# Two transformer layers on eight cores: the order of the first microseconds, of the first scores and value pieces, and of the last head and the output

## The chip, the cores and the metric

The kernel runs on all 8 cores of one Trainium2 chip, two dies of four cores. Each core works on its own two rows of the batch (a row is 256 tokens of 128 features) and the cores exchange nothing. Every core runs the same program. The time is device microseconds of the slowest core, and a kernel's time is the median of its runs. The engines of a core run beside each other, each through its own list of instructions in order, and wait for each other by semaphores: TensorE (PE) multiplies and transposes into the eight PSUM banks, VectorE (DVE), ScalarE (ACT) and GpSimd (POOL) compute, SyncE (SP) issues transfers.

## What is computed

Two layers, each of an attention-like part and a feed-forward part. Shift, scale and gate of each part come from a condition per row.

```python
mod = (silu(c) @ wmod)                      # per layer: shift, scale, gate for each of two parts
gate = sign(gate) * max(|gate|, 0.25)

h = layernorm(x) * (1 + scale) + shift      # layer 0, part 1 (SCAN)
g = sigmoid(h . Wg + bg)                    # one gate a token
H[t] = (1 - g[t]) * H[t-1] + g[t] * h[t]    # over the 256 tokens
x = x + gate * (H @ Wout.T + bout)

h = layernorm(x) * (1 + scale) + shift      # layer 0, part 2 (CHOOSE)
pick = argmax over 64 of (h @ m1 @ m2 + mb) # in each of 8 groups
x = x + gate * (relu(h . w1[pick]) . w2[pick] + b2)

h = layernorm(x) * (1 + scale) + shift      # layer 1, part 1 (ATTEND), 16 heads of 64
q, k = rotary(h @ wq.T), rotary(h @ wk.T);  v = h @ wv.T
x = x + gate * (softmax(causal(q k.T / 8)) v @ wo.T)

h = layernorm(x) * (1 + scale) + shift      # layer 1, part 2 (GELU)
x = x + gate * (gelu(h @ U1 @ V1 + b1) @ U2 @ V2 + b2)
```

All of it is in float32, apart from the masks of the choice, which are bfloat16.

## The kernel before

Tokens stand in tiles of 128, two to a row, four to a core. Each engine's program is written out by hand in one order, with `wait_ge` on named semaphores. Nothing is planned or reordered by a scheduler, so the order in the source is the order on each engine. An instruction that waits holds all that stand behind it on its engine. The names of the four parts are SCAN, CHOOSE, ATTEND and GELU; rows are 0 and 1, and `last_row` is 1.

*The beginning.* SP issues row 0 of x, the first piece of `wmod`, row 1 of x and then all weights. ACT issues `cT`, `wg`, `bg` and `bout`; POOL `ident` and `woutT`. While they land, PE runs fillers (`keep_warm`, L864): 128x512 bfloat16 products of a constant whose results nobody reads. DVE finds the statistics of row 0 (`find_stats`, L309), POOL 1/sqrt (L588), DVE normalises (`xn`, L327), PE transposes (`to_d_major`, L869), and DVE's `modulate` (L335) makes `hT`, for which it also needs the modulation products (L848). Then PE's `find_z` (L888) makes the scan's gate. It waits for `hT`, `wg` and `bg`. ACT takes two sigmoids (L719, L722), DVE the gated input (L396) and the scan (L401), and PE's `scan_out` (L898) adds the output product to a bank in which `scan_bias` (L892, which waits for `bout`) has laid the bias. Between them on PE stands the product of m1 and m2 (L966).

*Attention.* A unit is a pair of heads; there are 16 units, `UNITS`, eight a row. For each, PE projects q and k (`project`, L1051), DVE shuffles and multiplies (L460, L463), POOL multiplies and adds (L641, L650; for unit 0 DVE adds, L470), PE forms scores (L1067), DVE the masked row maxima (L479, L481), ACT the exps (`exps`, L783, L785), DVE the inverse of the sums (L490, L492), PE transposes the probabilities and the inverse (`turn`, L1079, L1084), ACT copies them to SBUF (`turned_to_sbuf`, L776), PE weighs the values (`weigh`, L1099), DVE scales (`scale_heads`, L508), and PE multiplies by `wo` (`project_out`, L1125). The values of row 0 that units 0 to 3 need come from two products of 512 columns (`first_v`, L1037), one for each tile, into the banks `FIRST_V_BANKS`, copied by ACT (`first_v_out`, L802). The scores of unit 1 go to banks 3 and 2. Row 1's feed-forward product of CHOOSE (`feed_out`, L946) stands among these.

*The end.* Behind the last unit stand `up` (L1021), ACT's gelus (L831) and `down` (L1029) for each row, then DVE's last addition (L571) and the output transfer (L294).

## Time and profile before

| | us |
|---|---|
| median of 3 runs | 125.18 (125.13 to 125.64) |
| the profiled execution | 125.64 |
| its span, on its slowest core (4) | 123.8 |
| spans of the eight cores | 121.7 to 123.8 |

| engine | busy us | share of the span |
|---|---|---|
| PE | 113.9 | 92% |
| DVE | 86.9 | 70% |
| ACT | 70.3 | 57% |
| POOL | 63.8 | 52% |

The span goes from the first to the last instruction on a core, and the profiled execution's own time holds that of its slowest core and what lies around it. Busy shares are means over stages with different limits. A row of the timeline gives start, duration, engine, source line, operation, what is written and read, the count where several are merged, and in brackets how long the engine had stood idle before it and what ended that. A float32 product appears as two matmuls in the records. In the chain of waits, each piece is what released the next.

### The profile page before, as it was taken

Reading aid. Unit: us, or ns where it says so; the run is one execution under the profiler, and the core shown is the slowest. Engines: PE = TensorE matmul, PEld = TensorE weight load, DVE = VectorE, ACT = ScalarE, POOL = GpSimd, SP = SyncE. Lnnn points to the kernel's source line nnn. Section 1 sums busy time; section 2 is a strip of 40 time slices with the busy share of each in tenths; the row PEclk is TensorE's granted clock in tenths of the full one; section 3 lists DMA queues with packets and bytes.
Section 4 is the critical chain, followed back from the end, with each engine's and each line's share of the span. In section 5 each row is a group of like instructions: output and inputs, shape, how many; then the busy total and the mean of one; then the engine's idle time right before and its main releaser. Section 6 shows DMA issues by size and latency. Waiting matters only on the chain.

```text
span 123.8 us, 2508 instructions; the slowest of 8 cores (121.7 to 123.8 us)
## 1 busy us (share of the span) xinstructions
PE 113.9 (92%) x761; PEld 83.6 (68%) x762; DVE 86.9 (70%) x348; ACT 70.3 (57%) x219; POOL 63.8 (52%) x68
## 2 busy tenths in 40 slices
PE   5998989998999699899999999999999998989891
PEld 1454666764685396676786787687678666678890
DVE  6544878656699969896778669869768796744411
ACT  3224180564135726956955865775695594995350
POOL 4234170352446983788497866498489572000400
DMA  3598999200000000000000000000000000000011
GB/s 77 95 236 151 279 351 330 105 5 0 0 0 0 3 0 5 0 0 5 0 0 5 0 0 0 5 0 3 3 0 0 5 0 0 0 0 8 0 42 42
DMA packets 3741, 5.44 MB, mean 44 GB/s; under 512 B 1134, under 2 KB 2671, under 8 KB 3728
## 3 DMA queue, kind: packets, MB, share of 16 engines
q1 hardware_dynamic: 3086, 5.02, 13.0%
q10 hardware_dynamic: 578, 0.13, 1.7%
q0 software_dynamic: 64, 0.13, 0.5%
q8 instruction: 6, 0.10, 0.3%
q14 instruction: 7, 0.06, 0.1%
HBM read 5.02 MB, written 0.26 MB: 43 GB/s over the span
## 4 chain that ended last, share of the span: by engine, by line
PE 73%; DVE 10%; ACT 5%; DMA 5%; issue 3%; SPq 1%; POOL 1%; DVEq 0%; ACTq 0%
PE bank L1051 10%; PE bank L1099 9%; PE bank L1067 9%; PE bank L1079 7%; PE bank L1037 6%; PE bank L1125 6%; DMA x<-in_x_dram 5%; PE bank L946 3%; PE bank L922 3%; PE bank L1084 3%; PE bank L1029 2%; PE bank L869 2%; PE bank L907 2%; PE bank L917 2%; ACT turned L776 1%
## 5 line engine op out<-in xcount | busy, mean ns | idle before, releaser
L641 POOL TENSOR_TENSOR rope_b<-rope_s,rope_tab 128x512 f32<-128x512 f32 x16 | 20.4, 1273 | 16.5 <-DVE rope_s L460 14.4
L650 POOL TENSOR_TENSOR qk<-rope_a,rope_b 128x512 f32<-128x512 f32 x15 | 19.1, 1276 | 1.2
L588 POOL TENSOR_TENSOR rstd<-var_eps,minus_half 128x2 f32<-128x2 f32 x8 | 5.9, 742 | 25.6 <-DVE var_eps L320 25.5
L776 ACT ACTIVATE turned<-bank 128x512 f32<-128x512 f32 x32 | 17.4, 595 | 2.2 <-PE bank L1084 2.0
L1051 PE MATMUL bank<-hT,w_attn 128*128 128x256 f32 x64 | 16.5, 381 | 0.0
L1067 PE MATMUL bank<-qk 64*128 64x128 f32 (+1 forms) x128 | 14.8, 350 | 1.2 <-ACT val L802 1.2
L785 ACT ACTIVATE probs<-bank,nmax 128x256 f32<-128x256 f32 x32 | 15.4, 481 | 0.0
L481 DVE CUSTOM_DVE_ANT_0 bank<-bank,causal 128x256 f32<-128x256 f32 x32 | 14.9, 466 | 0.0
L1099 PE MATMUL bank<-turned,val 128*64 128x256 f32 (+1 forms) x128 | 13.9, 338 | 0.8 <-ACT turned L776 0.8
L783 ACT ACTIVATE probs<-bank,nmax 128x128 f32<-128x128 f32 x32 | 11.8, 368 | 3.1 <-DVE nmax L481 3.1
L1099 PEld LDWEIGHTS bank<-turned,val 128*64 128x64 f32 x128 | 8.0, 136 | 8.1 <-issue 5.9
L1079 PE MATMUL bank<-ident,probs 128*128 128x128 f32 x96 | 13.1, 273 | 0.0
L1067 PEld LDWEIGHTS bank<-qk 64*128 64x128 f32 x128 | 8.4, 186 | 6.7 <-issue 3.8
L797 ACT ACTIVATE val<-bank 128x256 f32<-128x256 f32 x12 | 4.6, 382 | 14.5 <-PE bank L1037 14.5
L1051 PEld LDWEIGHTS bank<-hT,w_attn 128*128 128x128 f32 x64 | 11.1, 190 | 1.5 <-issue 0.5
L460 DVE STREAM_SHUFFLE rope_s<-bank 128x512 f32<-128x512 f32 x16 | 11.7, 729 | 0.0
L1079 PEld LDWEIGHTS bank<-ident,probs 128*128 128x128 f32 x96 | 11.0, 141 | 0.1
L479 DVE CUSTOM_DVE_ANT_0 bank<-bank,causal 128x128 f32<-128x128 f32 x32 | 9.5, 297 | 2.1 <-PE bank L1067 1.9
L463 DVE TENSOR_TENSOR rope_a<-bank,rope_tab 128x512 f32<-128x512 f32 x16 | 10.8, 674 | 0.0
L1037 PE MATMUL bank<-w_attn,hT 128*128 128x256 f32 (+1 forms) x28 | 10.5, 458 | 0.0
L508 DVE TENSOR_TENSOR oT<-bank,turned 128x256 f32<-128x256 f32 x16 | 6.7, 420 | 2.4 <-PE bank L1099 2.4
L460 DVE LOAD_MASK_SELECT rope_s<-bank x16 | 0.2, 14 | 11.4 <-PE bank L1051 11.2
(119 smaller groups left out, 223.5 us busy)
## 6 DMA issues: line engine op xcount, KB each, us to landing
w_attn<-in_w_attn_dram SPq DMA_DIRECT2D x3, 512.0 KB, 6.8
wmod<-in_wmod_dram SPq DMA_DIRECT2D x4, 192.0 KB, 7.1
w<-in_w_dram SPq DMA_DIRECT2D x2, 256.0 KB, 7.7
rope_tab<-in_rope_dram SPq DMA_DIRECT2D x1, 512.0 KB, 8.0
woT<-in_woT_dram SPq DMA_DIRECT2D x1, 512.0 KB, 9.2
x<-in_x_dram SPq DMA_DIRECT2D x2, 128.0 KB, 4.3
out_dram<-x SPq DMA_DIRECT2D x2, 128.0 KB, 1.7
m_bias<-in_m_bias_dram SPq DMA_DIRECT2D x1, 130.0 KB
```

What stands on the lines that cost most here:

```text
L460: dve.stream_shuffle(rope_s[:, u % 2, :], project_bank(u)[:, :], SWAP).then_inc(swapped, 1)
L481: dve.tensor_tensor_reduce(s[:, P:3 * P], s[:, P:3 * P], causal[:, :], -1.0, FAR, ALU.add, ALU.min, nmax[:, h % 4, 1:2]).then_inc(nmax_don ...
L641: pool.tensor_tensor(rope_b[:, u % 2, :], rope_s[:, u % 2, :], rope_tab[:, 2:4, :].rearrange("p a t -> p (a t)"), ALU.mult)\
L650: pool.tensor_tensor(qk[:, u % QK_DEPTH, :], rope_a[:, u % 2, :], rope_b[:, u % 2, :], ALU.add)\
L776: act.activation(turned[:, h % 4, :], turn_bank(u, side)[:, :], ACT.Copy).then_inc(turned_out, 1)
L783: act.activation(probs[:, h % 4, 0:P], s[:, 0:P], ACT.Exp, bias=nmax[:, h % 4, 0:1], scale=-1.0, accum_out=rsum[:, h % 4, 0:1])
L785: act.activation(probs[:, h % 4, P:3 * P], s[:, P:3 * P], ACT.Exp, bias=nmax[:, h % 4, 1:2], scale=-1.0, accum_out=rsum[:, h % 4, 1:2]).th ...
L1037: return pe.matmul(psum, hT[:, r, tok], w_attn[:, 2, cols], start=True, stop=True)
L1051: last = pe.matmul(project_bank(u)[:, i * T:(i + 1) * T], w_attn[:, i, cols], hT[:, r, :], start=True, stop=True)
L1067: last = pe.matmul(score_bank(h)[:, at], pair[:, queries], pair[:, keys], start=True, stop=True)
L1079: pe.transpose(turn_bank(u, side)[:, cols], probs[:, h % 4, cols], ident[:, :])
L1099: last = pe.matmul(weigh_bank(u)[side, kt * P:T], val[:, t, kt, head * DH:(head + 1) * DH], turned[:, h % 4, 2 * kt * P:(2 + kt) * P], sta ...
```

## The change

Four things are edited; the sums computed are the same.

1. *The first microseconds.* PE runs nine fillers ahead instead of eight. The transposes of row 0 stand ahead of the first gate products, and the fillers between them and behind them, three in all, become one behind the gate products; another follows the m1 and m2 product. On DVE the modulation of row 0 stands ahead of the statistics of row 1, in SCAN, and ahead of row 1's gated input, in CHOOSE.
2. *First scores.* PE forms the scores of unit 0 ahead of both value pieces. The second piece goes to bank 4 instead of 3, and the wait for ACT's two copies stands ahead of `feed_out(1, ...)` instead of the scores of unit 1. ACT does exp, copy, exp, copy instead of copy, exp, exp, copy.
3. *The last unit.* The output product of unit 13 stands behind the transposes of the last inverse. DVE, not ACT, copies the second head of unit 15, with a semaphore of its own, `last_turned`.
4. *The output.* Row 1's `down` writes its two tiles to banks 5 and 7. DVE adds them one by one, SP sends the first tile and ACT the second.

```diff
-FIRST_V_BANKS = (6, 3)
+FIRST_V_BANKS = (6, 4)
-DOWN_Y = (6, 5)
+DOWN_Y = ((6, 6), (5, 7))
...
-            for r in range(ROWS):
-                sp.wait_ge(each["x"][r], nth("x", GELU))
-                sp.dma_start(out[:, r * NT:(r + 1) * NT, :], row_tiles(r)).then_inc(s_out, 16)
-            sp.wait_ge(s_out, 16 * ROWS)
+            sp.wait_ge(each["x"][0], nth("x", GELU))
+            sp.dma_start(out[:, 0:NT, :], row_tiles(0)).then_inc(s_out, 16)
+            sp.wait_ge(each["x"][last_row], nth("x", GELU))
+            sp.dma_start(out[:, TILES - NT:TILES - 1, :], x[:, TILES - NT:TILES - 1, :]).then_inc(s_out, 16)
+            sp.wait_ge(s_out, 16 * (ROWS + 1))
...
             normalise(SCAN, 0)
+            modulations(slice(SCAN, SCAN + 1))
+            modulate(SCAN, 0, bank[0][:, 0:T])
             dve.wait_ge(s_x[1], 16)
             find_stats(SCAN, 1)
-            modulations(slice(SCAN, SCAN + 1))
-            modulate(SCAN, 0, bank[0][:, 0:T])
             find_moments(SCAN, 1)
...
             normalise(CHOOSE, 0)
+            modulate(CHOOSE, 0, bank[4][:, 0:T])
             gated_input(1)
-            modulate(CHOOSE, 0, bank[4][:, 0:T])
             scan(1)
...
+            dve.wait_ge(turned_ps, 2 * UNITS)
+            dve.tensor_copy(turned[:, (2 * UNITS - 1) % 4, :], turn_bank(UNITS - 1, 1)[:, :]).then_inc(last_turned, 1)
             scale_heads(UNITS - 2)
...
-            for r in range(ROWS):
-                add_gated(GELU, r, bank[DOWN_Y[r]][:, 0:T])
+            add_gated(GELU, 0, bank[DOWN_Y[0][0]][:, 0:T])
+            dve.wait_ge(each["biased"][last_row], nth("biased", GELU))
+            for j in range(NT):
+                i = last_row * NT + j
+                dve.wait_ge(each["y"][last_row], nth("y", GELU) + j)
+                dve.tensor_tensor(x[:, i, :], x[:, i, :], bank[DOWN_Y[last_row][j]][:, j * P:(j + 1) * P], ALU.add)\
+                   .then_inc(each["x"][last_row], 1)
...
-            first_v_out(0)
             for h in range(2):
                 exps(h)
-            first_v_out(1)
+                first_v_out(h)
...
                 turned_to_sbuf(u, 0)
-                turned_to_sbuf(u, 1)
+                if u < UNITS - 1:
+                    turned_to_sbuf(u, 1)
...
+            act.wait_ge(each["x"][last_row], nth("x", GELU) + 1)
+            act.dma_start(out[:, TILES - 1, :], x[:, TILES - 1, :]).then_inc(s_out, 16)
...
-            keep_warm(5, 8)
+            keep_warm(5, 9)
             pe.wait_ge(silu_done, 1)
             modulation_products(SCAN)
+            pe.wait_ge(s_ident, 16)
+            to_d_major(SCAN, 0, halves(bank[0]))
             gate_products(SCAN, 7, 0)
             keep_warm(5, 1)
-            pe.wait_ge(s_ident, 16)
-            to_d_major(SCAN, 0, halves(bank[0]))
-            keep_warm(5, 2)
...
             pe.matmul(bank[5][:, :], m1T[:, :], m2_bias[:, :], start=True, stop=True).then_inc(m12_ps, 1)
+            keep_warm(1, 1)
...
-                if u == UNITS - 1:
-                    project_out(u - 2)
                 pe.wait_ge(inv_done, u + 1)
...
-                pe.wait_ge(turned_out, 2 * u + 2)
+                pe.wait_ge(turned_out, 2 * u + (1 if u == UNITS - 1 else 2))
+                if u == UNITS - 1:
+                    pe.wait_ge(last_turned, 1)
...
             pe.wait_ge(s_attn_w[2], 16)
+            scores(0)
             first_v(0)
-            scores(0)
             pe.wait_ge(L[CHOOSE]["picked"][1], 2)
             first_v(1)
             project(3)
+            scores(1)
             pe.wait_ge(L[ATTEND]["v"][0], 2)
-            scores(1)
...
             turn(UNITS - 1)
+            project_out(UNITS - 3)
             weigh(UNITS - 2)
```

The order on PE at three places follows. At the start of the program, before (L864 fillers, L848 modulation products, L857 gate products, L869 transposes, L888 the scan's gate, L966 the product of m1 and m2, L898 the scan's output):

```order
L864 MATMUL bank5<-filler 128x512 x8
L848 MATMUL bank6<-silu,wmod 128x2 x2
L857 MATMUL bank7<-wmod,silu 128x128 x2
L864 MATMUL bank5<-filler 128x512
L869 MATMUL bank0<-ident,xn 128x128 x2
L864 MATMUL bank5<-filler 128x512 x2
L888 MATMUL bank2<-hT,wg 128x256
L892 MATMUL bank4<-bout,ones 128x256
L966 MATMUL bank5<-m2_bias,m1T 128x512
L898 MATMUL bank4<-woutT,scanned 128x128 x2
```

and after, where the same code stands some ten lines further on:

```order
L875 MATMUL bank5<-filler 128x512 x9
L859 MATMUL bank6<-silu,wmod 128x2 x2
L880 MATMUL bank0<-ident,xn 128x128 x2
L868 MATMUL bank7<-wmod,silu 128x128 x2
L875 MATMUL bank5<-filler 128x512
L898 MATMUL bank2<-hT,wg 128x256
L902 MATMUL bank4<-bout,ones 128x256
L976 MATMUL bank5<-m2_bias,m1T 128x512
L875 MATMUL bank1<-filler 128x512
L908 MATMUL bank4<-woutT,scanned 128x128 x2
```

The transposes moved ahead of the gate products, and the fillers apart.

At the first scores (L1067, L1078 after; value pieces L1037, L1048 after; projection L1051, L1062 after), before:

```order
L937 MATMUL bank4<-hitsT,first_bf 128x256 x2
L1037 MATMUL bank6<-w_attn,hT 128x512
L1067 MATMUL bank2<-qk 128x128
L1067 MATMUL bank1<-qk 128x128
L1067 MATMUL bank2<-qk 128x256
L1067 MATMUL bank1<-qk 128x256
L1037 MATMUL bank3<-w_attn,hT 128x512
L1051 MATMUL bank0<-hT,w_attn 128x256 x2
L1067 MATMUL bank3<-qk 128x128
L1067 MATMUL bank2<-qk 128x128
L1067 MATMUL bank3<-qk 128x256
L1067 MATMUL bank2<-qk 128x256
```

and after:

```order
L947 MATMUL bank4<-hitsT,first_bf 128x256 x2
L1078 MATMUL bank2<-qk 128x128
L1078 MATMUL bank1<-qk 128x128
L1078 MATMUL bank2<-qk 128x256
L1078 MATMUL bank1<-qk 128x256
L1048 MATMUL bank6<-w_attn,hT 128x512
L1048 MATMUL bank4<-w_attn,hT 128x512
L1062 MATMUL bank0<-hT,w_attn 128x256 x2
L1078 MATMUL bank3<-qk 128x128
L1078 MATMUL bank2<-qk 128x128
L1078 MATMUL bank3<-qk 128x256
L1078 MATMUL bank2<-qk 128x256
```

The scores of unit 0 moved ahead of the first value piece, and the second piece from bank 3 to bank 4.

At the last unit (L1084, L1093 after, transposes of the inverse; L1125, L1136 after, output product; L1099, L1110 after, weighing), before:

```order
L1079 MATMUL bank3<-ident,probs 128x128 x3
L1125 MATMUL bank7<-woT_gated,oT 128x128 x2
L1084 MATMUL bank0<-ident,inv_wide 128x128
L1084 MATMUL bank3<-ident,inv_wide 128x128
L1099 MATMUL bank6<-turned,val 64x256 x2
L1099 MATMUL bank6<-turned,val 64x128 x2
L1099 MATMUL bank4<-turned,val 64x256 x2
L1099 MATMUL bank4<-turned,val 64x128 x2
```

and after:

```order
L1090 MATMUL bank3<-ident,probs 128x128 x3
L1093 MATMUL bank0<-ident,inv_wide 128x128
L1093 MATMUL bank3<-ident,inv_wide 128x128
L1136 MATMUL bank7<-woT_gated,oT 128x128 x2
L1110 MATMUL bank6<-turned,val 64x256 x2
L1110 MATMUL bank6<-turned,val 64x128 x2
L1110 MATMUL bank4<-turned,val 64x256 x2
L1110 MATMUL bank4<-turned,val 64x128 x2
```

The output product of unit 13 moved behind the transposes of the inverse; the weighings keep their order.

## Rows read from the trace of the kernel before

**Rows 1.** The cores: time from first to last instruction, TensorE's granted clock.

```profile
core 0: 122.8 us, clock 1.000
...
core 4: 123.8 us, clock 1.000
```

**Rows 2.** The page's chain, and its pieces in time: start us, us, what.

```profile
PE 73%; DVE 10%; ACT 5%; DMA 5%; issue 3%; SPq 1%; POOL 1%; DVEq 0%; ACTq 0%
...
12.29 0.68 PE bank L898 x4
...
37.93 0.86 PE bank L1037 x2
...
42.19 0.49 ACT val L802
...
43.65 2.00 PE bank L946 x16
...
50.93 0.44 PE bank L1084 x2
...
100.05 0.23 PE bank L1084 x2
...
111.25 0.87 PE bank L1099 x8
...
121.25 0.42 DVE x L571
```

**Rows 3.** Timeline, core 4, beginning: start, us, engine, line, operation, idle before.

```profile
1.45 3.59 PE L864 MATMUL bank<-filler 128*128 128x512 bf16 x8 [1.45 <-DVE filler L404]
...
5.21 0.99 PE L848 MATMUL bank<-silu,wmod 128*128 128x2 f32 x4 [0.16 <-DMA wmod<-in_wmod_dram]
...
7.78 0.48 DVE L309 BATCH_NORM_STATS2 stats<-x 128x6 f32<-128x128 f32 x2 [2.02 <-DMA x<-in_x_dram]
...
8.10 0.19 POOL L617 TENSOR_SCALAR minus_bg<-bg 128x1 f32<-128x1 f32 x1 [2.98 <-DMA bg<-in_bg_dram]
...
8.43 0.54 DVE L335 TENSOR_SCALAR hT<-bank,modT 128x256 f32<-128x256 f32 x1
...
9.12 1.19 PE L888 MATMUL bank<-hT,wg 128*128 128x256 f32 x2 [0.16 <-DVE hT L335]
...
10.11 0.75 PE L892 MATMUL bank<-bout,ones 128*128 128x256 f32 x2
```

**Rows 4.** The same of PE on core 7.

```profile
4.83 0.85 PE L848 MATMUL bank<-silu,wmod 128*128 128x2 f32 x4
...
6.52 0.38 PE L869 MATMUL bank<-ident,xn 128*128 128x128 f32 x2
...
7.71 0.67 PE L888 MATMUL bank<-hT,wg 128*128 128x256 f32 x2 [0.38 <-DVE hT L335]
```

**Rows 5.** Core 3's PE timeline; core 0's tile wmod; core 0's PE timeline.

```profile
9.52 0.67 PE L892 MATMUL bank<-bout,ones 128*128 128x256 f32 x2 [0.45 <-DMA bout<-in_bout_dram]
...
DMA to landing us min/median/max: 3.4/7.5/9.8
...
14.99 0.58 PE L848 MATMUL bank<-silu,wmod 128*128 128x2 f32 x4
```

**Rows 6.** Timeline, core 4, around the first scores.

```profile
37.47 0.68 DVE L470 TENSOR_TENSOR qk<-rope_a,rope_b 128x512 f32<-128x512 f32 x1
...
38.92 0.68 DVE L463 TENSOR_TENSOR rope_a<-bank,rope_tab 128x512 f32<-128x512 f32 x1
...
40.47 0.37 ACT L783 ACTIVATE probs<-bank,nmax 128x128 f32<-128x128 f32 x1 [1.04 <-DVE nmax L481]
```

**Rows 7.** Timeline, core 4, the last head's copies.

```profile
110.02 1.08 ACT L776 ACTIVATE turned<-bank 128x512 f32<-128x512 f32 x2 [0.23 <-PE bank L1084]
```

**Rows 8.** The page: the costliest groups (busy, mean ns, idle), and DMA issues.

```profile
L460 DVE STREAM_SHUFFLE rope_s<-bank 128x512 f32<-128x512 f32 x16 | 11.7, 729 | 0.0
...
out_dram<-x SPq DMA_DIRECT2D x2, 128.0 KB, 1.7
```

More of the change, by code:

```diff
@@ L217, in program @@
             sem(f"attend_{n}") for n in ("qk_ps", "swapped", "turned_cos", "turned_sin", "added_by_dve", "added_by_pool"))
+        last_turned = sem("attend_last_head_turned")
         oT_ps, oT_out, y_add = (sem(f"attend_{n}") for n in ("oT_ps", "oT", "y_add"))
@@ L1028, in down @@
                     for j in range(NT):
-                        last = pe.matmul(bank[DOWN_Y[r]][:, j * P:(j + 1) * P], hid[:, r, c, j * P:(j + 1) * P],
-                                         uv2_gated[:, r, c, :], start=(c == 0 and j == 0), stop=(c == FC - 1),
-                                         skip_group_check=True)
-                if c == FC - 1:
-                    last.then_inc(each["y"][r], 1)
+                        last = pe.matmul(bank[DOWN_Y[r][j]][:, j * P:(j + 1) * P], hid[:, r, c, j * P:(j + 1) * P],
+                                         uv2_gated[:, r, c, :], start=(c == 0 and (j == 0 or r == last_row)),
+                                         stop=(c == FC - 1), skip_group_check=True)
+                        if c == FC - 1 and (j == NT - 1 or r == last_row):
+                            last.then_inc(each["y"][r], 1)
             def project_v(r, psum, tok, cols):
```

## The prediction, made before the result was known

> **What bounds the kernel now.** I read the cores first, then the page's shares, then the chain of waits, and last the timelines of the three places that the change touches. The cores [rows 1] show two things. The time is that of the slowest of eight, core 4 with 123.8 us, and the same program ends 1.0 us earlier on core 0. So what one core loses, and not the mean, is what the time shows. The profiled execution took 125.64 us against a span of 123.8, so 1.8 us lie around the span; it is 0.46 us over the median of 125.18.
>
> The chain of waits [rows 2] is PE for 73% of the span, and from 50.93 to 100.05 us, in 78 pieces of which the first and the last stand there, it is nothing but PE. Nothing in that long middle is edited. A core that enters it earlier by some amount also leaves it earlier by that amount, so the question is what the edits give ahead of it and behind it.
>
> The beginning is a chain across engines. On core 4 [rows 3] the fillers start 0.43 apart for 512 columns, which is TensorE's lower level, 1.2 GHz, though the granted clock reads 1.00 there. The product for the scan's gate (L888) takes 1.19 us on core 4 and 0.67 on core 7 [rows 4]: it is still at the lower level on core 4 at 9.12 and at 2.4 GHz on core 7 at 7.71. In front of it DVE stood at the statistics of row 1 until their transfer had landed at 7.78 [rows 3], although row 0, which the chain needs, was ready to go on. POOL's wait shows that bg, on which L888 also waits, landed only at 8.10 on core 4 [rows 3].
>
> **The change at the beginning.** Fillers: nine ahead, one behind the gate products, one behind the m1T product, eleven in all before and after, so no work is added. Followed on core 4: the ninth filler ends 0.43 later, at about 5.27, against modulation products that started at 5.21: +0.06. They take 0.84, the transposes 0.43 at the lower level, then 0.2 until DVE sees them, and hT takes 0.54: hT is there at about 7.3 instead of 8.98, since neither gate products nor row 1's transfer lie ahead of it any more. The gate products (0.85) and one filler (0.43) now stand between and end at about 7.8, and bg lands at 8.1. So L888 starts at about 8.1 instead of 9.12: 1.0 gained.
>
> Not all of it reaches the scan's output product (L898, 12.29). There are two ways to it. Through ACT and DVE it is 12.29 - 9.12 = 3.17 behind L888, so 11.3. Through PE stand L888, L892 and the m1T product L966, and now the filler: at the upper level 0.43, 0.43 and 0.86 us (a value piece, 512 columns as L966, takes 0.86 there [rows 2]), at the lower twice that. Core 4 reached the upper level during L892, whose two halves took 0.75 against L888's 1.19, at about 10.4 [rows 3]. If it does so again, L966 runs from 9.9 to about 11.2 and the filler ends at 11.4 to 11.8. I take L898 at 11.6, a gain of 0.7; the bounds are 1.0 (the ACT way alone) and 0.4 (PE at the lower level throughout).
>
> On a core that is at the upper level early, core 7 [rows 4], transposes at 6.52 move to behind the modulation products, which start 0.43 later and take 0.7: 4.83 + 0.43 + 0.7 = 5.97, some 0.5 earlier, and hT and L888 follow by the same 0.5. On a core whose small transfers land late, it is less: core 3's L892 waited for bout until 9.52, and on core 0 a piece of the modulation weights took 9.8 us to land, where the median of the four is 7.5, and the product that waits for the third piece began at 14.99 [rows 5]. The rows don't tell whether it waited; if it did, what is won at the start on core 0 is lost again there. From 0 to 0.5, then, by core.
>
> In row 0 of the next sublayer, hT now stands ahead of the gated input of row 1. The gated input occupies DVE for 0.3; hT still waits for its transposes. I put 0.1 on it (0 to 0.3).
>
> **In the middle.** The chain [rows 2] has the first value piece (37.93, 0.86) and then the first scores at 38.79. Their last operand, qk, was ready when DVE's addition ended, 37.47 + 0.68 = 38.15 [rows 6]; so the scores can start 0.5 earlier. The row maxima cannot use all of it: DVE's cosine product runs from 38.92 and gives way at 39.5, where the first maximum started at 39.70. So the first exp starts 0.2 earlier, at 40.3 instead of 40.47 [rows 6]. ACT before did exp, exp, copy without a pause from 40.47 to 42.68; now it does exp, copy, exp, copy, and the copy of the first value piece, formerly hidden in ACT's wait ahead of the exps, is on the path with 0.49 (a start-to-start step of two such copies): 42.68 - 0.2 + 0.49 = 42.97. The second scores were held by that last copy until 42.7, since the value stood in bank 3; now it stands in bank 4, and they wait for PE alone. PE's queue from 38.2 is scores, two value pieces and a projection, four groups of 0.86 to 0.95, so the second scores start at about 42.0 and end at 42.9. The feed-forward product L946, now the one that waits for the copies, starts at 43.05 instead of 43.65 [rows 2]. Behind it on PE stands the first turn, and DVE's gate waits for its end. I take 0.4 gained, since a matmul that starts out of a wait here loses up to 0.1; bounds 0.5 and 0. It would be 0 if DVE, which rotates the fourth pair only behind the later inverse (the second exp ends 0.2 later than before), rather than the product, set the pace.
>
> **At the end.** The last weighing waits for two copies of 128x512 on ACT, one behind the other, [rows 7] at 110.02 with 1.08 together, and starts at 111.25 [rows 2]. Now DVE takes the second. The trace has no plain copy on DVE; its nearest rows are DVE's shuffle of a tile of this size out of a bank with 729 ns [rows 8] and ACT's two copies, 0.54 each [rows 7]. I take 0.65. Both copies then run together, from about 109.7, the inverse's transposes standing ahead of the output product instead of behind it [rows 7], and end by 110.5. The last weighing is then held by the one before it on PE, which keeps its place (the same products stand ahead of it in another order) or comes 0.1 later, at 110.1, and takes 0.87: 111.0 to 111.1. DVE has the copy ahead of the scaling of unit 14, which waits for that unit's weighing, until about 111, anyway. Gained 0.2 (0 to 0.3).
>
> The last addition was 128x256 with 0.42 behind the last product [rows 2]. It becomes two of 128x128, the first of which can run beside the last product: 0.28 left, taken between 0.42 and half of it. Gained 0.15 (0 to 0.2). The output row goes as two halves, issued by SP and by ACT; a whole row took 1.7 us to land [rows 8], and I cost the halves the same, 0.1 either way. ACT has nothing behind its issue.
>
> **The sum.** Core 4 in the profiled execution: 0.7 + 0.1 + 0.4 + 0.2 + 0.15 = 1.55, so 125.64 - 1.55 = 124.1. There the late core is the slowest and has most to gain. In a run at the median, 125.18, I count less at the start, by cores like 7, 3 and 0: with 0.3 for the 0 to 0.5 that is 0.3 + 0.1 + 0.4 + 0.2 + 0.15 = 1.15, and 1.1 since the slowest of eight gains least: 124.1 as well. **I predict 124.1 us**, 0.9% less.
>
> **Rivals.** *The start's gain is lost to the transfers* on whichever core is then slowest. For it: rows 5. Against: core 0 has 1.0 us in hand before it is as late as core 4 [rows 1]. It gives 125.18 - (0.4 + 0.2 + 0.15) = 124.4, and 124.6 if the middle gives 0.2 only.
>
> *The middle brings nothing*, since the copy now on ACT's path and the later inverse take what the early scores give. It gives 125.18 - (0.45 + 0.2 + 0.15) = 124.4; with both rivals true, 124.8.
>
> *The clock rises later* (this is the slower side). Two fillers fewer stand between the silu and L888, and L892 then waits idle for bout, by 1.5 us on a core like 3. Core 4 waited for wmod ahead of its modulation products, with an idle PE, and rose late; core 7 went on at 4.83, when its fillers ended, and rose early [rows 3, 4]. If on the slowest core the level now rises only behind the first mask product, then L966, the filler, the output product, modulations, transposes and that mask product run at 1.2 GHz. Their work at 2.4 GHz is 0.86 + 0.2 + 0.45 + 0.35 + 0.3 + 0.86 = 3.0 (512 columns as before, 128 columns a quarter of it), and takes as much again; core 4's late rise already paid some 0.8 of it. So 2.2 is lost against 1.55 gained: 125.64 + 0.65 = 126.3. It decides once more than 1.5 us of such work is left at the lower level. Against it: the ninth filler closes just the gap ahead of the modulation products.
>
> The Trainium skill, "TensorE: Matmul & The Clock Gate", Part 1, says that half rate is the default and that sustained activity of the array lifts it, which is what would make this rival true; by it the same edit also favours the opposite, a core 4 that rises as early as core 7. By that rule the slowest core's L966 would be over 0.6 earlier, near 123.5, and the trace agrees [rows 3, 4] in that the core without the gap rose first.
>
> **How the numbers follow.** Forecast 0.70; transfers 0.14; middle 0.12; clock 0.04. The range of the forecast alone is 123.5 to 124.6; the two mild rivals reach to 124.9, so the range is 123.5 to 124.9. A change of 0.5%, 0.63 us, is about what a measurement of this kernel can tell from none; that bound is 124.55. Below it lie the forecast with 0.68 of 0.70 and about half of the mild rivals: 0.79 faster. The same: 0.17. Slower, over 125.8: 0.04, the clock.
>
> **What would show it.** Right: L888 starting 0.5 to 1.0 us earlier on all cores; the second scores no longer released by ACT's copy, and L946 of row 1 about 5.3 behind the end of L937 instead of 5.7 (37.93 to 43.65); the last weighing released by PE and not by ACT; about 0.3 between the last product and the last output issue. Wrong: L888 at half rate on more cores than two; the first row maximum released by ACT; the DVE copy over 1 us or ahead of the last weighing; a landing of the halves over 1.9 us.

## The result: 124.66 us, and the profile after

The changed kernel takes **124.66 us** (median of 20 runs, 123.56 to 126.68). The kernel before, in 20 runs beside it, takes 125.49 (125.13 to 129.82). The ratio of the two is 0.990, 95% interval 0.987 to 0.993. Here and below, a ratio counts only executions within 1.5% of the fastest of their kernel and with no die behind the other, and so leaves out six of the twenty changed ones (125.99 to 126.68), where of those before only the one at 129.82 lies over 1.5% above the fastest. By the medians of all twenty the change gives 0.83 us, 0.7%, and the 1.0% of the ratio is the gain without the late executions.

The cores of the profiled execution (124.37 us), the slowest, the fastest, and the two that the prediction followed, answer to [rows 1]: time from first to last instruction, and granted clock.

```profile
core 0: 121.0 us, clock 1.000
...
core 3: 122.6 us, clock 0.986
core 4: 121.6 us, clock 1.000
...
core 7: 122.4 us, clock 1.000
```

Core 4 was the slowest with 123.8 and is now 2.2 us earlier. Core 3, at 122.6 in both, is the slowest now, and it is the only one with a granted clock under 0.99. Over all 160 core executions of the 20 runs the median span is 121.6; over the 272 of the kernel before that ran beside the first experiments it is 122.6. **So the median core gained 1.0 us, and the slowest of eight 0.8 by the medians of all executions, 1.2 by the ratio.**

Where it came from can be read by stages. Four instructions of DVE and the end of the span are marks in each core's timeline. The table has the medians over eight cores of the two profiled executions; from the second row on, no core lies over 0.02 us from its median up to the last addition.

| stretch | before | after | change |
|---|---|---|---|
| start to DVE's addition for the first rotation (L470, after L472) | 36.27 | 35.49 | -0.78 |
| from there to GELU's first hT (L335, after L337) | 70.45 | 70.61 | **+0.16** |
| from there to the last scaling (L508, after L510) | 4.24 | 3.88 | -0.36 |
| from there to the end of the last addition to x | 9.51 | 9.43 | -0.08 |
| from there to the end of the span | 2.16 | 2.07 | -0.09 |

The sum is -1.15. The first row is the loose one: up to that mark the cores of one execution lie up to 2.2 us apart (35.3 to 37.5 before), so -0.78 is one sample. Since all that follows takes nearly the same on every core (to 0.02 us, the last row to 0.2), a core's span less the other rows gives its first stretch in every execution. By that working the median core gains 0.65 there (36.24 to 35.58, over 968 core executions with the old beginning and 544 with the new one), and the slowest of eight 0.37 (37.24 to 36.87, medians over 121 and 68 executions; 95% interval about 0 to 0.5). The 0.37, with the other four rows, makes 0.74, near the 0.83 of the medians.

**The beginning.** Timeline of the changed kernel, core 4, as in [rows 3]: start, us, engine, line, operation, idle before.

```profile
1.45 4.02 PE L875 MATMUL bank<-filler 128*128 128x512 bf16 x9 [1.45 <-DVE filler L406]
5.26 0.85 PE L859 MATMUL bank<-silu,wmod 128*128 128x2 f32 x4
...
6.75 0.54 DVE L337 TENSOR_SCALAR hT<-bank,modT 128x256 f32<-128x256 f32 x1 [0.38 <-PE bank L880]
...
7.56 0.70 PE L898 MATMUL bank<-hT,wg 128*128 128x256 f32 x2 [0.27 <-DMA bg<-in_bg_dram]
...
10.25 0.68 PE L908 MATMUL bank<-woutT,scanned 128*128 128x128 f32 x4 [0.17 <-DVE scanned L403]
```

The idle time between fillers and modulation products is gone. The product for the scan's gate (L898, before L888) starts at 7.56, not 9.12, and at the upper level: 0.70 us, where before it took 1.19. That is the best case. On core 7, the other one that the prediction followed, the same product starts 0.61 later than in the profiled execution before (7.71, [rows 4]) and at the lower level:

```profile
8.32 1.06 PE L898 MATMUL bank<-hT,wg 128*128 128x256 f32 x2
```

The same place on core 3, with its windows (busy times of PE, PEld, DVE, ACT, POOL, then the granted clock, DMA share and GB/s):

```profile
7.94 1.00 PE L898 MATMUL bank<-hT,wg 128*128 128x256 f32 x2 [0.96 <-DMA bg<-in_bg_dram]
...
9.59 1.94 PE L976 MATMUL bank<-m_bias,m1T 128*128 128x512 f32 x2
...
8.00:12.00 4.00, 4.00 (x10) 2.21 (x11) 2.60 (x9) 1.28 (x3) 2.77 (x5) 0.57 0.66 125
```

Core 3 had been at the upper level: its first transposes took 0.41 us, against 0.66 on core 4. Then PE stood 0.96 us until bg had landed, and from 8 to 12 us the granted clock was 0.57, mostly 1.2 GHz. The product of m1 and m2 took 1.94 us instead of 1.02 (core 0). DVE's addition to x in the middle started at 44.81 on core 3 and at 43.16 on core 0, and the spans differ by the same 1.6 us.

**The middle.** Timeline, core 4, around the edit:

```profile
36.25 0.93 PE L1078 MATMUL bank<-qk 64*128 64x128 f32 x8 [0.32 <-issue]
...
38.27 0.37 ACT L792 ACTIVATE probs<-bank,nmax 128x128 f32<-128x128 f32 x1 [1.44 <-DVE nmax L483]
...
41.02 2.05 PE L956 MATMUL bank<-w,hid 128*128 128x128 f32 x16 [0.21 <-ACT val L811]
...
43.17 0.42 DVE L346 TENSOR_TENSOR step<-bank,gate 128x256 f32<-128x256 f32 x1 [0.16 <-PE bank L956]
43.23 1.27 POOL L659 TENSOR_TENSOR qk<-rope_a,rope_b 128x512 f32<-128x512 f32 x1
...
43.63 1.15 DVE L304 TENSOR_TENSOR x<-x,step 128x256 f32<-128x256 f32 x1
```

The same two additions in the kernel before, core 4, and ahead of them the inverse of the sums:

```profile
42.22 0.18 DVE L490 RECIPROCAL inv<-rsum 128x4 f32<-128x4 f32 x1
...
44.94 1.27 POOL L650 TENSOR_TENSOR qk<-rope_a,rope_b 128x512 f32<-128x512 f32 x1
...
46.20 0.42 DVE L302 TENSOR_TENSOR x<-x,step 128x256 f32<-128x256 f32 x1
```

The inverse in the changed kernel, core 4:

```profile
40.51 0.18 DVE L492 RECIPROCAL inv<-rsum 128x4 f32<-128x4 f32 x1 [0.50 <-ACT probs L794]
```

DVE's addition to x took 0.42 us before and takes 1.15 now. It starts 0.4 us behind GpSimd's addition (L659) and ends 0.28 behind it. Before, it started as GpSimd's ended and was done 0.41 behind. The addition is on the chain of the slowest core in both kernels, core 4 before and core 3 after:

```profile
46.20 0.42 DVE x L302
...
44.81 1.16 DVE x L304
```

GpSimd's addition has moved too. Measured from DVE's addition for the first rotation (the table's mark), the inverse starts at 5.04 us instead of 4.75, since ACT now copies a value piece between the exps. The rotation of the fourth pair stands behind it on DVE, and GpSimd's addition of that pair starts at 7.77 instead of 7.48, on every core to 0.02 us. So it ends 0.29 later, DVE's addition ends 0.28 instead of 0.41 behind it, and the two make the +0.16 of the table.

**The end.** Timeline, core 4, against [rows 7] and the pieces at 111.25 and 121.25 in [rows 2]:

```profile
108.03 0.69 DVE L564 COPY turned<-bank 128x512 f32<-128x512 f32 x1 [0.53 <-PE bank L1093]
108.37 1.52 PE L1110 MATMUL bank<-turned,val 128*64 128x256 f32 x16
...
117.05 1.95 PE L1040 MATMUL bank<-uv_gated,hid 128*128 128x128 f32 x16
118.89 0.49 DVE L587 TENSOR_TENSOR x<-x,bank 128x128 f32<-128x128 f32 x2 [3.02 <-PE bank L1040]
119.20 0.34 SPq L296 DMA_DIRECT2D out_dram<-x  x1
119.40 0.35 ACTq L847 DMA_DIRECT2D out_dram<-x  x1
```

The last two weighings are one block of 16 matmuls in 1.52 us with no wait between them, and only 0.38 us of the additions lies behind the last product (119.00 to 119.38).

### The profile page after: what moved, and what is told of

Its sections match the earlier page's. It is cut to its first block, busy times and chain, and to the rows that moved or that the text cites. A ratio compares the mean times of both kernels' runs of the same rounds, so it can differ in the third digit from the quotient of the medians.

```text
span 122.6 us, 2511 instructions; the slowest of 8 cores (121.0 to 122.6 us)
## 1 busy us (share of the span) xinstructions
PE 112.9 (92%) x762; PEld 82.8 (68%) x762; DVE 88.3 (72%) x350; ACT 69.7 (57%) x218; POOL 64.3 (52%) x68
## 4 chain that ended last, share of the span: by engine, by line
PE 72%; DVE 12%; DMA 5%; ACT 4%; issue 3%; ACTq 1%; POOL 1%; DVEq 0%
PE bank L1110 10%; PE bank L1062 8%; PE bank L1078 8%; PE bank L1090 7%; PE bank L1136 6%; PE bank L1048 6%; DMA bg<-in_bg_dram 5%; PE bank L956 3%; PE bank L1093 3%; PE bank L932 2%; PE bank L1040 2%; PE bank L880 2%; DVE rope_s L462 2%; DVE rope_a L465 2%; PE bank L917 2%
## 5 line engine op out<-in xcount | busy, mean ns | idle before, releaser
L659 POOL TENSOR_TENSOR qk<-rope_a,rope_b 128x512 f32<-128x512 f32 x15 | 19.1, 1276 | 1.2
L785 ACT ACTIVATE turned<-bank 128x512 f32<-128x512 f32 x31 | 16.9, 596 | 1.3 <-PE bank L1093 1.0
L1062 PE MATMUL bank<-hT,w_attn 128*128 128x256 f32 x64 | 16.5, 381 | 0.0
L1078 PE MATMUL bank<-qk 64*128 64x128 f32 (+1 forms) x128 | 14.8, 349 | 0.4 <-issue 0.3
L1110 PE MATMUL bank<-turned,val 128*64 128x256 f32 (+1 forms) x128 | 13.7, 337 | 0.5 <-ACT turned L785 0.5
L1110 PEld LDWEIGHTS bank<-turned,val 128*64 128x64 f32 x128 | 8.0, 136 | 7.5 <-issue 5.2
L1062 PEld LDWEIGHTS bank<-hT,w_attn 128*128 128x128 f32 x64 | 11.1, 190 | 1.5 <-issue 0.5
L1078 PEld LDWEIGHTS bank<-qk 64*128 64x128 f32 x128 | 8.4, 186 | 5.3 <-issue 4.4
L1048 PE MATMUL bank<-w_attn,hT 128*128 128x256 f32 (+1 forms) x28 | 10.4, 458 | 0.0
L1093 PE MATMUL bank<-ident,inv_wide 128*128 128x128 f32 x32 | 6.2, 276 | 1.4 <-DVE inv_wide L494 1.4
```

The lines of the kernel that those rows point to most:

```text
L659: pool.tensor_tensor(qk[:, u % QK_DEPTH, :], rope_a[:, u % 2, :], rope_b[:, u % 2, :], ALU.add)\
L785: act.activation(turned[:, h % 4, :], turn_bank(u, side)[:, :], ACT.Copy).then_inc(turned_out, 1)
L1048: return pe.matmul(psum, hT[:, r, tok], w_attn[:, 2, cols], start=True, stop=True)
L1062: last = pe.matmul(project_bank(u)[:, i * T:(i + 1) * T], w_attn[:, i, cols], hT[:, r, :], start=True, stop=True)
L1078: last = pe.matmul(score_bank(h)[:, at], pair[:, queries], pair[:, keys], start=True, stop=True)
L1110: last = pe.matmul(weigh_bank(u)[side, kt * P:T], val[:, t, kt, head * DH:(head + 1) * DH], turned[:, h % 4, 2 * kt * P:(2 + kt) * P], sta ...
```

## The experiments

Each experiment gives a ratio to the kernel before on the same chip, and the spans of all eight cores in every execution. The slowest of eight moves with rare events, so the median over core executions is given beside it (four executions, all over 140 us, are left out of these counts). Theory: the gain of the start is real on the median core, but it brings TensorE into an idle wait on small transfers, in which its level can fall. The middle loses because DVE's addition is held by GpSimd's, which itself comes later.

**Part 1 alone**, DVE's two moved modulations included.

```diff
-            keep_warm(5, 8)
+            keep_warm(5, 9)
...
+            to_d_major(SCAN, 0, halves(bank[0]))
             gate_products(SCAN, 7, 0)
             keep_warm(5, 1)
-            to_d_major(SCAN, 0, halves(bank[0]))
-            keep_warm(5, 2)
...
+            keep_warm(1, 1)
```

> The kernel before with part 1 alone: nine fillers, transposes ahead of the gate products, one filler behind them and one behind the m1 and m2 product, and DVE's two modulations ahead of row 1's work. Theory A (the start brings what the prediction says, and its price in TensorE's clock is rare): 0.5 to 0.9 us less than before, about 124.8; DVE's first rope shuffle 0.4 to 0.8 us earlier on the median core. Theory B (clock): the two fillers taken away let the level fall or rise late on the slowest core, so the median core gains 0.6 us but the slowest gains 0.2 us or less, 125.3, and the spans of the cores lie in two or three separate groups 1 us apart.

Measured: 125.46 us, ratio 1.001 (0.998 to 1.005). The median core is at 121.9 against 122.6, 0.7 less. Theory B came in this: the median core gains what was forecast, the slowest nothing that can be measured. The twelve executions fall into two kinds. Six lie at 124.78 to 125.08, where the kernel before beside it has six of 35, and six at 125.84 and more; so a typical execution does gain, and late ones take the gain back. In its profiled execution the two slowest cores, 7 (124.4 us) and 5 (123.3 us), show why:

```profile
10.05 1.19 PE L891 MATMUL bank<-bout,ones 128*128 128x256 f32 x2 [1.69 <-DMA bout<-in_bout_dram]
11.04 1.91 PE L965 MATMUL bank<-m_bias,m1T 128*128 128x512 f32 x2
...
10.49 1.13 PE L965 MATMUL bank<-m_bias,m1T 128*128 128x512 f32 x2 [1.79 <-DMA m_bias<-in_m_bias_dram]
```

The first two rows are core 7, the third core 5. On both, TensorE stands 1.7 to 1.8 us for a small transfer; on core 7 the level also falls (two products at half rate), on core 5 it doesn't. Both hold the scan's output product, which is queued behind them.

**Part 2 alone**, with its second bank and ACT's order.

```diff
-            first_v(0)
             scores(0)
+            first_v(0)
...
-            pe.wait_ge(L[ATTEND]["v"][0], 2)
             scores(1)
+            pe.wait_ge(L[ATTEND]["v"][0], 2)
```

> The kernel before with part 2 alone: scores of unit 0 ahead of the value pieces, second piece in bank 4, exps and copies in turn. Theory A (from the trace of the changed kernel): row 1's feed-forward product is 0.5 us earlier, but DVE's addition to x (0.42 us before) then starts while GpSimd's addition for the rotation runs, takes about 1.15 us, and the chain behind it is 0.1 to 0.2 us later than before: 125.6 to 125.7. Theory B (the prediction's 0.4 us is there and was only hidden by other parts): 125.1, with the addition at 0.42 us.

Measured: 125.46 us, ratio 1.001 (0.998 to 1.004), median core 122.9, 0.3 more. The second stretch of the table is 70.61, to the hundredth what it is in the changed kernel, and the addition is held here too (core 4):

```profile
44.18 1.16 DVE L302 TENSOR_TENSOR x<-x,step 128x256 f32<-128x256 f32 x1
```

**Part 3 alone.** PE's order and waits go with it as in the change.

```diff
-                turned_to_sbuf(u, 1)
+                if u < UNITS - 1:
+                    turned_to_sbuf(u, 1)
...
+            dve.tensor_copy(turned[:, (2 * UNITS - 1) % 4, :], turn_bank(UNITS - 1, 1)[:, :]).then_inc(last_turned, 1)
             scale_heads(UNITS - 2)
```

> The kernel before with part 3 alone: the output product of unit 13 behind the transposes of the last inverse, DVE copies the last head. Theory A (trace of the changed kernel): the last weighing follows the one before it without a wait, 0.35 us less, 125.1. Theory B (the prediction's term): 0.2 us less, 125.3.

Measured: 125.01 us, ratio 0.9985 (0.995 to 1.002), median core 122.2, 0.4 less. The stretch from hT to the last scaling is 3.87 instead of 4.24: 0.37, theory A.

**Part 4 alone.**

```diff
-DOWN_Y = (6, 5)
+DOWN_Y = ((6, 6), (5, 7))
...
+            act.dma_start(out[:, TILES - 1, :], x[:, TILES - 1, :]).then_inc(s_out, 16)
```

> The kernel before with part 4 alone: row 1's last product in two banks, two additions, two output transfers. Theory A (trace of the changed kernel, 0.38 us from the last product's end to the last addition's end instead of 0.45): 0.08 us less, 125.4. Theory B (the prediction's term): 0.15 us less. A third, the two transfers land later than one: 0.1 us more.

Measured: 125.19 us, ratio 1.001 (0.998 to 1.003), median core 122.4, 0.2 less. The additions end 0.09 earlier (9.42 for 9.51) and the rest of the span is 2.06 for 2.16, so the half that goes out earlier does bring something: 0.19 together, above the 0.08 of theory A and a little above the 0.15 of the prediction's term.

On the median core the four parts make -0.7 + 0.3 - 0.4 - 0.2 = -1.0, what the whole change gave. By the slowest core no part alone shows a gain outside its interval, and the four ratios together stay at 1.00, where the whole has 0.990. Each interval reaches 0.3 to 0.5 us to either side, as much as a part gives. Stage by stage they do add up: each row behind the mark changes by the same amount in its part alone as in the whole, and the slowest core's first stretch gains 0.37 (the result's section).

**The maxima ahead of the gated step.** If the held addition is what costs the middle's gain, then taking other work from behind it must give time although the addition stays held. The edit is made to the changed kernel.

```diff
             row_max(2)
+            row_max(3)
             apply_gate(CHOOSE, 1, bank[FEED_Y[1]][:, 0:T])
             add_step(dve, CHOOSE, 1)
-            row_max(3)
```

> The changed kernel with one more edit: DVE finds the second head's row maxima of unit 1 ahead of the gated step of CHOOSE's row 1 and its addition to x, not behind them. Theory A (the middle's gain is lost since DVE's addition to x is held until GpSimd's addition ends, and DVE is the bound behind it): the addition still takes 0.8 to 1.15 us, but 0.67 us of maxima no longer stands behind it, so the chain from the first turn on is 0.4 to 0.6 us earlier: the median core's span 0.5 less than that of the changed kernel, and 1.3 to 1.5 us less than before at the slowest core, 124.0. Theory B (TensorE is the bound there and DVE's late addition costs nothing): the same as the changed kernel, 0.9 us less than before.

Measured: 124.14 us, ratio 0.989 (0.986 to 0.993), median core 121.0, 0.6 under the changed kernel; the second stretch is 70.14 instead of 70.61. Theory A. The rows of core 4:

```profile
42.78 1.28 POOL L659 TENSOR_TENSOR qk<-rope_a,rope_b 128x512 f32<-128x512 f32 x1
43.05 0.14 DVE L483 DVE_READ_ACCUMULATOR2_ANT nmax<- 128x1 f32 x1
43.05 0.42 DVE L346 TENSOR_TENSOR step<-bank,gate 128x256 f32<-128x256 f32 x1
43.51 0.83 DVE L304 TENSOR_TENSOR x<-x,step 128x256 f32<-128x256 f32 x1
```

The addition now starts 0.73 behind GpSimd's and takes 0.83; before it started 0.40 behind and took 1.15. In both it ends 0.28 behind GpSimd's end, on all eight cores. So the maxima went into time that was there: 0.16 us of DVE's wait ahead of the gated product and 0.32 of the hold are 0.48, and the stretch is 0.47 shorter. DVE's gated product (L346), which reads a bank and only one tensor of SBUF besides, takes its 0.42 beside the same GpSimd addition. So the addition is not slower, it is held while GpSimd's runs. The Trainium skill, "SBUF — State Buffer", section "Who interferes with whom", says this: a DVE instruction with two SBUF inputs contends with a GpSimd instruction that reads SBUF, while one with a single SBUF input outside the two-port modes does not. It adds that the order of issue decides who blocks whom. The traces agree on both: here GpSimd's addition starts first, and DVE's takes 0.83 to 1.15 us; in the kernel before DVE's started at 46.20 as GpSimd's ended at 46.21, and took its 0.42.

**Two fillers back.**

```diff
             gate_products(SCAN, 7, 0)
-            keep_warm(5, 1)
+            keep_warm(5, 3)
```

> The changed kernel with two more fillers, three behind the first gate products instead of one, as many as stood there in the kernel before. Theory A (the missing fillers let TensorE's level fall or rise late): the granted clock of a core is under 0.99 in 1 to 2 of 100 core executions instead of 9 of 160, the median core is the same or up to 0.2 us later, and the slowest core is 0.1 to 0.4 us earlier than in the changed kernel. Theory B (late small transfers alone make the level fall, whatever stands ahead): 5 of 100 again, and 0.1 to 0.3 us slower than the changed kernel, because the product for the scan's gate is held on cores where bg lands early.

Measured: 124.78 us (123.89 to 125.03), ratio 0.994 (0.992 to 0.997). No core of 96 had a clock under 0.99, and no run was over 125.03, where five of the changed kernel's twenty were over 126. The median core is at 121.65, the same. But a typical run is no better than the changed kernel's 124.66. The fillers seem to cut the tail, not the typical time; the later runs bear on that.

**Two fillers ahead of the bias product.**

```diff
+            keep_warm(1, 2)
             pe.wait_ge(s_scan_b, 16)
             scan_bias(0)
```

with the maxima moved as above.

> The changed kernel with the maxima moved as in the other variant and two fillers between the product for the scan's gate and the bias product, where TensorE waits for bout on some cores. Theory A (the fillers there lie beside ACT's and DVE's way to the scan's output and keep the level up): as the variant with the maxima alone, 124.0, with clocks under 0.99 in 1 to 2 of 100 core executions, so 0.1 to 0.3 us less at the slowest core: 123.8. Theory B (TensorE's own way to the scan's output is the longer one): 0.2 to 0.4 us more than the variant with the maxima alone.

Only six executions: 125.39 us, the same as the 125.37 of the kernel before beside it, since three of the six lie at 126.37 to 126.47; the ratio without those three is 0.988 (0.983 to 0.993). The median core is at 121.1, as with the maxima alone, so the fillers cost nothing on it, but 4 of 48 core executions had a clock under 0.99. They didn't keep the level up: the forecast of theory A on that point failed.

**The change without part 2.** The scores, value pieces, banks and ACT's order as before, the rest as changed (the diff is that of part 2 alone, reversed).

> The changed kernel without part 2: first scores, value pieces, banks, exps and copies as in the kernel before, parts 1, 3 and 4 as changed. Theory A (part 2 costs 0.1 to 0.2 us through the held addition to x): 0.1 to 0.2 us less than the changed kernel, 1.0 to 1.1 less than before, with the addition to x at 0.42 us. Theory B (part 2 gives its 0.4 us): 0.4 us more than the changed kernel, 0.5 less than before.

Measured: 124.52 us, ratio 0.990 (0.987 to 0.994), median core 121.4, 0.2 less than the changed kernel. Theory A: part 2 costs a little. On core 4 the same three instructions stand so:

```profile
42.86 1.27 POOL L659 TENSOR_TENSOR qk<-rope_a,rope_b 128x512 f32<-128x512 f32 x1
43.65 0.42 DVE L346 TENSOR_TENSOR step<-bank,gate 128x256 f32<-128x256 f32 x1 [1.01 <-PE bank L957]
44.11 0.42 DVE L304 TENSOR_TENSOR x<-x,step 128x256 f32<-128x256 f32 x1
```

Of the 1.01 us of waiting for row 1's feed-forward product part 2 leaves 0.16: the product comes 0.56 earlier and DVE gets there 0.29 later. This wait had kept DVE's addition clear of GpSimd's. Which share of the loss is ACT's new order alone no run separates.

**Maxima moved and two fillers back, together.** The diffs of both stand above.

> The changed kernel with both edits that were tried apart: maxima of unit 1's second head ahead of the gated step, and three fillers behind the first gate products. Theory A (two independent causes): the median core 0.5 to 0.6 us under the changed kernel's 121.6, clocks under 0.99 in at most 2 of 100 core executions, the slowest core 124.0 to 124.3 with few runs over 126, 1.1 to 1.4 us less than before. Theory B (no clock fall in the run with fillers was chance): 5 of 100 again, and the slowest core as with the maxima alone or later.

Six executions: 124.49 us, ratio 0.989 (0.984 to 0.994), median core 121.2, 1 of 48 clocks under 0.99. In keeping with theory A, but six executions cannot tell 2% from 6%.

**The same with bout issued early.**

```diff
             act.dma_start(bg[:, :], a["bg"].to_broadcast([P, 1])).then_inc(s_wg, 16)
+            act.wait_ge(bout_cleared, 1)
+            act.dma_start(bout[RANK_MASK:RANK_MASK + 1, :], a["bout"]).then_inc(s_scan_b, 16)
...
-            act.wait_ge(cleared, 1)
-            act.dma_start(bout[RANK_MASK:RANK_MASK + 1, :], a["bout"]).then_inc(s_scan_b, 16)
```

> As the variant with both edits, and ACT issues the transfer of bout right behind bg, at about 2.1 us instead of 3.3, ahead of its table load. Theory A (late small transfers hold TensorE's queue on the slowest core): bout lands 0.8 to 1.2 us earlier, no core waits over 0.5 us for it, the slowest core is 0.1 to 0.4 us earlier than without this edit. Theory B (the m1 and m2 transfers or bg, which land about then, hold the same queue, or the slowest core is set by the clock's late rise): 0.1 us either way.

bout landed at 4.6 to 7.0 us instead of 6.7 to 9.5, and no core waited for it. Yet the time is 124.72, ratio 0.993 (0.990 to 0.997), median core 121.3, and 5 of 88 clocks were under 0.99, with three fillers. Theory B, and the case for the fillers falls with it. The next variant shows what took bout's place.

**bout early, one filler.** The two diffs above without the fillers.

> The changed kernel with the maxima moved and bout issued early, but one filler behind the gate products as in the changed kernel. Theory A (the idle time ahead of the bias product is what lets the level fall): clocks under 0.99 in at most 2 of 100 core executions, although the fillers are not back, and the slowest core at 123.7 to 124.0, the best of the variants. Theory B (the idle time ahead of the product for the scan's gate does it): 5 of 100 again, the slowest core as with the maxima alone.

Six executions: 124.95 us against 125.42, median core 121.0, 5 of 48 clocks under 0.99. The ratio, 0.985 (0.978 to 0.993), rests on three of the six, the other three being at 125.07 to 125.67. Theory A failed: the falls are no fewer. The slowest core of the profiled execution, 4 (123.3 us):

```profile
9.80 0.68 PE L909 MATMUL bank<-woutT,scanned 128*128 128x128 f32 x4 [0.48 <-DVE scanned L404]
11.44 0.61 PE L860 MATMUL bank<-silu,wmod 128*128 128x2 f32 x4 [0.96 <-DMA wmod<-in_wmod_dram]
...
11.00:14.00 3.00, 2.56 (x9) 1.53 (x10) 2.18 (x11) 0.56 (x1) 0.69 (x1) 0.68 1.01 297
```

With bout out of the way TensorE is through the scan's output early enough to meet the next transfer, the second piece of the modulation weights; it stands there 0.96 us, and the level falls behind it (0.68 over 3 us).

**No part 2, but the maxima moved.** Is part 2 worth anything once DVE's order is mended?

> The changed kernel without part 2, and with the maxima of unit 1's second head ahead of the gated step of CHOOSE's row 1, where DVE waits 1.0 us for TensorE in the order of the kernel before. Theory A (part 2 has nothing to give once DVE's order is mended, since the maxima fit into that wait and the addition to x then starts as GpSimd's ends): from DVE's first rope addition to GELU's first hT 69.9 to 70.0 us, 0.5 less than before and 0.1 to 0.2 less than the changed kernel with the maxima moved (70.14), the addition at 0.42 us; the median core 120.8 to 121.0. Theory B (part 2 gives its gain once the maxima are out of the way): 70.3 to 70.45, the same as before, and the median core 0.3 us more than with part 2 and the maxima moved (121.0).

Measured: **123.86 us, ratio 0.986 (0.981 to 0.991)**, median core 120.95, the second stretch 69.99 us. Theory A: 0.15 less than with part 2 (70.14) and 0.46 less than in the kernel before. The addition starts 0.01 before GpSimd's ends and is not held:

```profile
42.52 1.27 POOL L659 TENSOR_TENSOR qk<-rope_a,rope_b 128x512 f32<-128x512 f32 x1
43.32 0.42 DVE L346 TENSOR_TENSOR step<-bank,gate 128x256 f32<-128x256 f32 x1 [0.38 <-PE bank L957]
43.78 0.43 DVE L304 TENSOR_TENSOR x<-x,step 128x256 f32<-128x256 f32 x1
```

This is the version with the lowest median, under both kernels; by the stretch, which is the same on all cores to 0.02 us, its lead over the changed kernel (0.62) and over the moved maxima (0.15) is shown, while at the slowest core its interval overlaps that of the changed kernel, 0.987 to 0.993.

**The clock, over all runs.** The share of core executions with a granted clock under 0.99: with the old beginning 14 of 968 (1.4%), with the new beginning and one filler behind the gate products 31 of 544 (5.7%), with three fillers 6 of 232 (2.6%). That the new beginning makes the fall four times as frequent is shown. That the fillers cure it is not: none of 96 in one variant, 5 of 88 in another. In the changed kernel the nine such cores took 122.6 to 124.9 us, their median 123.9 against 121.6 of all, so such a core is about 2.3 us late, the waits ahead of the fall included. At least one fall stands in 24 of 68 executions (35%) with the new beginning and one filler, and in 14 of 121 (12%) with the old one.

The falls are not the whole tail. In three of the six late executions of the changed kernel the slowest core (124.2, 124.3 and 124.7 us) had a granted clock of 1.000. No trace of those three is kept. A trace of part 3 alone, with the old beginning, shows one way to it, on core 7, whose mean granted clock over its span of 124.9 us reads 1.000:

```profile
11.71 1.91 PE L970 MATMUL bank<-m_bias,m1T 128*128 128x512 f32 x2
...
13.42 0.95 PE L902 MATMUL bank<-woutT,scanned 128*128 128x128 f32 x4
```

Both run at the lower level, where the upper takes 1.02 and 0.68. The level rose late on this core, and the count by the granted clock does not see that.

## Why the prediction was right, and where not

The time (124.66 in 123.5 to 124.9) and the sign came out, and the size nearly (0.9% forecast; 0.7% by the medians of all executions, 1.0% by the ratio). The time is 0.56 above the forecast 124.1; 0.31 of that is the kernel before, whose median went from 125.18 to 125.49 with more runs. Its steps did not all hold.

- *The beginning* was forecast at 0.3 for the slowest core of a run at the median, with 0.1 more in CHOOSE, and gave that core 0.37 (the median core 0.65). The product for the scan's gate starts at 7.55 on the median core instead of 8.41, inside the forecast 0.5 to 1.0, but not on all cores, as the prediction has it: cores 1 and 7 have it 0.28 and 0.61 later, core 4 1.56 earlier. The step that failed on core 4 is how much the scan's output would gain: it starts at 10.25 instead of 12.29, 2.0 earlier where 0.7 was taken. The level had risen by the gate products (0.65 us for four, before 1.20) and not only during the bias product, so L908 was released by DVE's scan, and the forecast 11.6 with TensorE's queue as the bound didn't apply. On cores 2, 3, 6 and 7 it was TensorE's queue that L908 waited for.
- *CHOOSE's hT* (0.1) lies within the first stretch, and the runs don't tell it apart.
- *In the middle* the steps up to the feed-forward product hold: the first exp 0.2 earlier against DVE's addition (2.80 behind it, before 3.00), the second scores no longer held by ACT, the product 0.56 earlier by the same measure (5.55 for 6.11; forecast 0.6). The step that failed is the one behind: "I take 0.4 gained". The forecast looked at TensorE's turn and DVE's gate, not at DVE's second instruction there, the addition to x, and what GpSimd does then. It measured +0.16 instead of -0.4. The rival that the middle brings nothing, at 0.12, was the true one, and part of its mechanism held: the copy on ACT's path makes the inverse, and with it GpSimd's addition, 0.29 later. What it left out is that DVE's addition is held to the end of GpSimd's, and its size is too mild: it took the gain as 0.
- *At the end* 0.36 came instead of 0.2, outside the stated 0 to 0.3. The copy on DVE took 0.69 (forecast 0.65), and the last weighing was held by PE's own order, as said. The term was mis-sized since it kept 0.87 us for each weighing; without a wait between them the two take 1.52.
- *The output* was forecast at 0.15, all at the additions, and gave 0.08 there and 0.09 behind. The first addition ran beside the last product, but 0.38 us stayed behind it instead of 0.28. The halves landed in 1.7 to 1.8 us, as taken.
- *The rival of the transfers* (0.14) holds in part: cores wait 0.3 to 1.8 us for bg, bout or m_bias, which fits a slowest core that gained 0.37 where the median core gained 0.65. For part 1 alone its outcome, no gain at the slowest core, is as good a description as any (ratio 1.001).
- *The rival of the clock* (0.04) was put as one outcome for the whole kernel. It is an event of a core execution. Mostly it is not the one described: the level rose in time and then fell behind a wait for a transfer. A late rise is seen too, in the trace of part 3 alone. Such events make up part of the spread from 123.56 to 126.68, where before sixteen of twenty lie between 125.13 and 125.64 and four above 126.5.

So the total lies in the range with a wrong term in it. The middle comes out 0.56 short of its term, the end 0.16 above its own, and the range, which the mild rivals had widened to 124.9, took the rest; that is partly luck. The forecast's 124.1 and the 124.4 of the rival of the middle are too close for the time to tell them apart; only the stretch does.

## What to carry to other kernels

When an edit brings an instruction forward, look at what runs on the other engines at its new time, not only at what releases it: a DVE addition of two SBUF tensors that slips under a GpSimd instruction waits for it to end, and an old idle wait may have been what kept the two apart. Before reordering two engines, look for an order on one that puts independent work into a wait that stands there already; here that gave 0.46 us with one moved line (70.45 to 69.99 without part 2). Where the time is the slowest of eight, count events per core execution beside the median: here one edit gained 0.65 us on the median core and 0.37 at the slowest, and made the falls of TensorE's level four times as frequent.

## What the runs showed of the hardware

- DVE's 128x256 float32 addition of two SBUF tensors, 0.42 us alone, ended 0.28 us behind the end of GpSimd's addition on every core in the profiled executions of the changed kernel, of part 2 alone and of the moved maxima, whether it had started 0.40 or 0.73 behind GpSimd's start (1.15 and 0.83 us). The gated product beside it, with one operand in a bank, took 0.42.
- In the five traces with a fall, TensorE's level fell to 1.2 GHz (granted clock 0.50) at 8 to 13 us, on one core of eight, behind two waits of 1.3 to 2.2 us together, of which one at least was for a transfer; core 5 of part 1 alone stood 0.59 and 1.79 us and kept the upper level. What decides between them these runs don't show.
- A copy of 128x512 float32 out of a bank took 0.69 us on DVE, and 0.59 to 0.62 on ACT, where two in a row took 1.08.
